# Depthwise convolution from two-row blocks on array quarters, with the residual rebuilt on TensorE at the end

**Trace summary.** How to read it: one execution, slowest core, us unless ns; L and a number is a source line. 1 busy time by engine, 2 the same in 40 slices (tenths; PEclk the granted TensorE clock), 3 DMA queues, 4 the chain that set the end, 5 groups by cost and what they waited for, 6 DMA issues and landing times.

```text
span 134.8 us, 3167 instructions
## 1 busy us (share of the span) xinstructions
PE 117.3 (87%) x1396; PEld 96.8 (72%) x1396; DVE 58.7 (44%) x155; ACT 40.2 (30%) x94; POOL 17.8 (13%) x14
## 2 busy tenths in 40 slices
PE   7998499999789999999899999999969666898830
PEld 7724432464479989898899999999959655696720
DVE  0002998359990225272900000000000998982882
ACT  3002005528996111011001110111011300777930
POOL 8922970005000000000000000000000000033000
PEclk9999955999999999999999999999999999999965
DMA  4999999999000000000999999999910000000367
GB/s 121 364 403 413 375 396 426 426 425 433 37 2 0 5 0 0 5 0 21 362 431 420 431 420 426 411 429 423 388 47 0 0 5 0 0 0 0 140 223 265
DMA packets 5373, 29.21 MB, mean 217 GB/s; under 512 B 736, under 2 KB 1280, under 8 KB 3952
## 3 DMA queue, kind: packets, MB, share of 16 engines
q1 hardware_dynamic: 5024, 28.85, 53.0%
q10 hardware_dynamic: 336, 0.16, 0.6%
HBM read 26.91 MB, written 2.10 MB: 215 GB/s over the span
## 4 chain that ended last, share of the span: by engine, by line
PE 41%; DMA 23%; DVE 20%; issue 5%; ACT 3%; SPq 3%; POOLq 1%; POOL 1%; DVEq 1%; ACTq 0%
DMA toep<-w_toep 18%; PE ps L781 9%; PE ps L651 7%; DVE toep L552 6%; PE ps L744 6%; PE ps L735 6%; PE ps L756 5%; DMA nat<-x_turned 5%; DVE arena L309 5%; PE ps L720 4%; SPq L317 3%; DVE st L557 3%; ACT toep L417 2%; PE ps L707 2%; DVE arena L303 2%
## 5 line engine op out<-in xcount | busy, mean ns | idle before, releaser
L552 DVE STREAM_TRANSPOSE toep<-nat 128x512 f32<-128x512 f32 x8 | 8.7, 1190 | 36.4 <-ACT nat L404 36.4
L781 PE MATMUL ps<-toep,x 128*64 128x128 f32 x360 | 21.3, 273 | 1.6 <-DMA toep<-w_toep 1.1
L781 PEld LDWEIGHTS ps<-toep,x 128*64 128x64 f32 x360 | 20.7, 137 | 2.0 <-DMA toep<-w_toep 1.4
L781 PE MATMUL ps<-arena,x 128*64 128x128 f32 x280 | 16.5, 273 | 0.0
L781 PEld LDWEIGHTS ps<-arena,x 128*64 128x64 f32 x280 | 16.4, 137 | 0.0
L404 ACT COPY nat<-ps 128x512 f32<-128x512 f32 x8 | 4.7, 587 | 35.8 <-PE ps L781 35.8
L355 POOL TENSOR_TENSOR gn<-gn,half 128x4 f32<-128x4 f32 x2 | 2.0, 1013 | 88.0 <-DVE gn L577 88.0
L799 PE MATMUL ps<-toep,tail 128*128 128x192 f32 (+2 forms) x44 | 8.0, 330 | 3.7 <-DVE toep L552 3.7
L651 PE MATMUL ps<-x,arena 128*64 128x512 f32 x16 | 10.5, 803 | 0.0
L707 PE MATMUL ps<-coef,arena 116*128 116x288 f32 x32 | 9.0, 421 | 1.6 <-DVE arena L309 1.6
L651 PE MATMUL ps<-nat,arena 128*64 128x512 f32 x16 | 10.4, 802 | 0.0
(11 more groups left out here) (113 smaller groups left out, 149.3 us busy)
## 6 DMA issues: line engine op xcount, KB each, us to landing
arena<-w_toep SPq DMA_DIRECT2D x4, 2240.0 KB, 16.2
toep<-w_toep SPq DMA_DIRECT2D x3, 2240.0 KB, 21.1
toep<-w_toep SPq DMA_DIRECT2D x3, 1600.0 KB, 23.4
x<-x_pix SPq DMA_DIRECT2D x8, 256.0 KB, 4.8
out<-toep SPq DMA_DIRECT2D x8, 256.0 KB, 2.2
nat<-x_turned SPq DMA_DIRECT2D x2, 512.0 KB, 7.3
arena<-c_ops SPq DMA_DIRECT2D x1, 1024.0 KB, 11.1
arena<-c_project SPq DMA_DIRECT2D x1, 512.0 KB, 8.4
```

The costliest lines, as they stand in the source:

```text
L552: nc.vector.transpose(dwt[:, :, 16 * t:16 * t + 16].rearrange("p g n -> p n g"), dw[:, :, 16 * t:16 * t + 16].rearrange("p c n -> p n c")) ...
L781: last = mm(ps[C * ch:C * ch + C, cp // 4, P * (cp % 4):P * (cp % 4) + P], rows, t[:, :, JY * (DELTA - d):JY * (DELTA - d) + JY], start=d ...
```

**Timings so far.**

| what | value |
|---|---|
| time, median of 3 runs | 136.43 us (136.03 to 138.83) |
| the profiled execution's own time | 136.54 us |
| its span in the trace | 134.8 us |
| PE busy (matmul) | 117.3 us, 87% |
| PE weight load busy | 96.8 us, 72% |
| DVE busy | 58.7 us, 44% |
| ACT busy | 40.2 us, 30% |
| moved by DMA | 29.21 MB |
| depthwise stage | 66.98 to 103.49 us |
| first GELU starts | 120.38 us |

**Computes.**

```python
# x: (8, 64, 32, 32)
def _L0_conv_ref(x, w1, b1, w2, b2, wr):
    xf = fftshift(fft2(x, norm='ortho'))
    # a 7x7 kernel for each image, from the mean magnitudes at the centre of the spectrum
    kern = _aniso_kernels(relu(center @ w1 + b1) @ w2 + b2)
    filt = conv_one(stacked_real_imag, kern)
    rr, ii = einsum('bchw,oc->bohw', real_f, wr), einsum('bchw,oc->bohw', imag_f, wr)
    return ifft2(ifftshift(complex(rr, ii)), norm='ortho').real + x

def _L1_conv_ref(x, dw_w, pw_w, gamma, beta, fc1_w, fc1_b, fc2_w, fc2_b):
    y = conv_general_dilated(x, dw_w, (1, 1), ((8, 8), (8, 8)), feature_group_count=64)  # 17x17
    y = einsum('oc,nchw->nohw', pw_w, y)
    y = (y - mean) * rsqrt(var + EPS) * gamma + beta    # mean and var of each image
    y = gelu(y)
    g = sigmoid(silu(mean_hw(y) @ fc1_w.T + fc1_b) @ fc2_w.T + fc2_b)
    return x + y * g[:, :, None, None]

out = _L1_conv_ref(_L0_conv_ref(x, ...), ...)
```

**Change tried.** The depthwise blocks hold two image rows instead of four: `x1` has 2 rows x 32 pixels x 2 channel halves on the partitions, with 24 row groups (16 and 4 of padding at either end) for each image. The roles in the matmul are exchanged: a 64x64 slice of the Toeplitz table is the stationary operand and 128 columns of `x1` (8 images by 16 groups) are the moving one, over nine offsets; four channels run on the four quarters of the array. A channel's table has 18 slots of 32 instead of 20, and two channels share 128 partitions. The first half of the tables is loaded once all operators are built, the second half once the filtering is done; no slot is used twice. `mixed` makes 64-column pieces in the new layout, and the `x` that VectorE adds comes from DRAM in that layout (`xadd`).

The transposes are done per image and interleaved with statistics. GELU reads PSUM, where before ScalarE had copied the planes to SBUF first. The residual is no longer made from `x1`: for each image TensorE multiplies an identity with `x` in the output's layout (`xres`, 2 MB from DRAM) and adds the mixing product of `u` in the same bank, after the GELU that frees the bank.

```diff
-            for cp in range(CP):
...
-                for d in range(-DELTA, DELTA + 1):
-                    for ch in range(2):
-                        rows = x1[:, CP * ch + cp, (DELTA + d) * B:(DELTA + d + GY) * B]
-                        t = toep(2 * cp + ch).rearrange("p (x s) -> p x s", s=SLOT)
-                        last = mm(ps[C * ch:C * ch + C, cp // 4, P * (cp % 4):P * (cp % 4) + P], rows,
-                                  t[:, :, JY * (DELTA - d):JY * (DELTA - d) + JY], start=d == -DELTA, stop=d == DELTA)
-                last.then_inc(ch_done, 2)
+            for t in range(STEPS_T):
...
+                if 2 * t % TGROUP == 0:
+                    pe.wait_ge(t_in[2 * t // TGROUP], 16)
                 for d in range(-DELTA, DELTA + 1):
+                    for r in range(2):
+                        for j in range(2):
+                            rows = slice(64 * r, 64 * r + 64)
+                            last = mm(ps[64 * j:64 * j + 64, 2 * (t // 4) + r, NBG * (t % 4):NBG * (t % 4) + NBG],
+                                      taps(2 * t + j)[rows, 64 * (DELTA - d):64 * (DELTA - d) + 64],
+                                      x1v[rows, 2 * t + j, :, DELTA + d:DELTA + d + GR],
+                                      start=d == -DELTA, stop=d == DELTA, skip_group_check=True)
+                last.then_inc(ch_done, 1)
...
-                for gy in range(GY):
-                    last = mm(ps[:, MIXED[b] + gy // 4, P * (gy % 4):P * (gy % 4) + P], u[:, b, P * gy:P * gy + P], wr, start=True, stop=True)
-                    if gy % 4 == 3:
+                wrv = wr.rearrange("p (h f o) -> p f h o", h=BH, f=2)
+                for g in range(GR):
+                    for f in range(2):
+                        last = mm(ps[64 * f:64 * f + 64, MIXED[b] + g // 8, 64 * (g % 8):64 * (g % 8) + 64],
+                                  u[:, b, 64 * g:64 * g + 64], wrv[:, f, :, :], start=True, stop=True)
+                    if g % 8 == 7:
                         last.then_inc(x1_psum, 1)
...
-            def residual(b, bank):
-
-                for g in range(GH):
-                    for gh in range(2):
-                        i = (DELTA + GH * gh + g) * B + b
-                        last = mm(ps[C * gh:C * gh + C, bank, P * g:P * g + P], x1[:, :, i], turn, start=True, stop=True)
-                last.then_inc(res_psum, 1)
+            def residual(i):
+
+                if i < 6:
+                    pe.wait_ge(gelu_done, i + 3)
+                else:
+                    pe.wait_ge(out_ready, i - 5)
+                bh = i % 2
+                rows = slice(C * bh, C * bh + C)
+                mm(ps[:, RES_BANK[i], :], eye, xres[:, i, :], start=True, stop=False, skip_group_check=True)
+                for jy in range(ROWS):
+                    last = mm(ps[C * jy:C * jy + C, RES_BANK[i], :], wr[rows, C * bh:C * bh + C],
+                              u[rows, i // 2, :].rearrange("p (g j x) -> p j g x", j=ROWS, x=N)[:, jy, :, :],
+                              start=False, stop=True, skip_group_check=True)
+                last.then_inc(res_psum, 1)
...
+            for b in range(6):
+                pointwise(b)
             group_mean(0)
-            pe.wait_ge(y_saved, 1)
-            pointwise(7, 0, P).then_inc(y_psum, 1)
+            pointwise(6)
             group_var(0)
-            late(2)
-            late(3)
+            pe.wait_ge(gelu_done, 1)
+            pointwise(7)
             pe.wait_ge(ve_ready, 1)
             group_mean(1)
-            late(4)
             group_var(1)
-            pe.wait_ge(y_saved, B)
+            pe.wait_ge(in_res, 16)
             fc1_product(0)
             for k in range(PAIRS):
-                if 5 + k < B:
-                    late(5 + k)
+                residual(2 * k) if k < 3 else None
...
                 fc2_product(k)
+                residual(2 * k + 1) if k < 3 else None
                 if k < PAIRS - 1:
                     fc1_product(k + 1)
+            residual(6)
+            residual(7)
...
-            for b in range(B):
-                act.wait_ge(y_stat, b + 1)
-                nc.scalar.copy(y[:, b, :], ps[:, Y_BANK[b], :]).then_inc(y_saved, 1)
-            act.wait_ge(y_saved, B)
...
-                nc.scalar.activation(y[:, b, :], y[:, b, :], ACT.Gelu, bias=gn[:, 6, b:b + 1],
+                nc.scalar.activation(y[:, b, :], ps[:, Y_BANK[b], :], ACT.Gelu, bias=gn[:, 6, b:b + 1],
...
+            def transposed(b):
+                nc.vector.transpose(dwt[:, b, :, :], dw[:, GR * b:GR * b + GR, :]).then_inc(dwt_ready, 1)
...
+                if c0 == 0:
+                    sp.wait_ge(built, len(BUILD))
+                if c0 == CH // 2:
                     sp.wait_ge(u_psum, B4)
```

More of the change, by code:

```diff
@@ L51 @@
 PAD = K // 2
-DELTA = PAD // JY
-GYP = GY + 2 * DELTA
-GH = GY // 2
+ROWS = 2
+GR = N // ROWS
+DELTA = PAD // ROWS
+GRP_PAD = GR + 2 * DELTA
 HPIX = PIX // 2
-SLOT = (2 * DELTA + 1) * JY
+SLOT = (2 * DELTA + 1) * ROWS
 TW = N * SLOT
-EDGE = 2 * N - 1
 HID = C // 8
-CP = C // 2
+CH = C // 2
+STEPS_T = C // 4
+NBG = B * GR
 TAPS2 = 64 + TAPS
@@ L67 @@
 GF = GY // 2
-SLOTS1, SLOTS2 = 21, 28
-TGROUP = 7
-TGROUPS = [(i, TGROUP) for i in range(0, SLOTS1 + SLOTS2, TGROUP)] + [(i, 5) for i in range(SLOTS1 + SLOTS2, C, 5)]
+TGROUP = 4
+TGROUPS = range(0, CH, TGROUP)
 def constants():
@@ L146, in constants, with build @@
         "project": project.reshape(P, -1), "expand": expand.reshape(HM, -1),
-        "turn": np.concatenate([
-            np.kron(np.eye(JY), np.eye(N)[::-1]).reshape(P, JY, N).transpose(0, 2, 1).reshape(P, P),
-            np.full((P, P), 1 / P)], 1),
+        "gmean": np.full((P, P), 1 / P), "eye": np.eye(P),
     }
     return {k: np.ascontiguousarray(v, dtype=np.float32) for k, v in out.items()}
-def build(nc, x, x_turned, weights, consts, out):
+def build(nc, x, x_turned, x_rows, x_out, weights, consts, out):
     ctx = ExitStack()
@@ L164, in build @@
         x0 = sb("x0", [P, GY, COLS])
-        x1 = sb("x1", [P, C, GYP * B])
-        arena = sb("arena", [P, 18432])
-        toep1 = sb("toep1", [P, SLOTS1, TW])
+        x1 = sb("x1", [P, CH, B * GRP_PAD])
+        x1v = x1[:, :, :].rearrange("p c (b g) -> p c b g", b=B)
+        xadd = sb("xadd", [P, 2, B, CH * (GR // 2)])
+        xres = sb("xres", [P, B, HPIX])
+        arena = sb("arena", [P, 11776])
+        toep1 = sb("toep1", [P, CH // 2 * TW])
         ops2 = arena[:, 0:8192].rearrange("p (g b n) -> p g b n", g=GY, b=B)
         hop = arena[:, 8192:8192 + 4 * B * HM].rearrange("p (q b m n) -> p q b m n", q=2, b=B, m=2)
-        opc_rows = arena[:, 12288:14336].rearrange("p (x n) -> p x n", x=XH)
+        opc_rows = toep1[:, 0:2048].rearrange("p (x n) -> p x n", x=XH)
         opc = opc_rows[0:OPK]
-        proj = arena[:, 14336:15360].rearrange("p (g q n) -> p g q n", g=GF, q=2)
-        mixc_rows = arena[:, 15360:15360 + GRP // 2 * JY * COEF].rearrange("p (g n) -> p g n", g=GRP // 2)
+        proj = toep1[:, 2048:3072].rearrange("p (g q n) -> p g q n", g=GF, q=2)
+        mixc_rows = toep1[:, 3072:3072 + GRP // 2 * JY * COEF].rearrange("p (g n) -> p g n", g=GRP // 2)
         mixc = mixc_rows[0:TAPS2]
-        toep2 = arena[:, 0:SLOTS2 * TW].rearrange("p (c n) -> p c n", c=SLOTS2)
+        taps1 = toep1[:, :].rearrange("p (c n) -> p c n", c=CH // 2)
+        taps2 = arena[:, 0:CH // 2 * TW].rearrange("p (c n) -> p c n", c=CH // 2)
         nat = sb("nat", [P, B4 * PIX])
         u = nat[:, :].rearrange("p (b n) -> p b n", b=B4)
[L179 to L182, removed]
+        dw = x0[:, :, :].rearrange("p g n -> p (g n)").rearrange("p (n c) -> p n c", c=CH)
+        dwt = xadd[:, :, :, :].rearrange("p k b n -> p (k b n)").rearrange("p (b g x) -> p b g x", b=B, g=GR)
+        y = x0[:, :, :]
+        yout = y
         xr = nat[:, 0:GF * COLS].rearrange("p (g n) -> p g n", g=GF)
@@ L199, in build @@
         w2, b1 = net2[:, 0:3 * TAPS2].rearrange("p (j k) -> p j k", j=3), net2[:, 3 * TAPS2:]
-        tables = sb("tables", [P, 2 * P])
-        turn, gmean = tables[:, 0:P], tables[:, P:2 * P]
+        gmean = sb("gmean", [P, P])[:, :]
+        eye = sb("eye", [P, P])[:, :]
         tail = sb("tail", [P, 3 * P + HID + 4])
@@ L230, in build @@
         t_in = [sem(f"t_in{g}") for g in range(len(TGROUPS))]
+        in_add, in_res = sem("in_add"), sem("in_res")
         out_done = sem("out_done")
@@ L254, in build @@
         bias_ready = sem("bias_ready")
-        res_psum, res_saved, out_ready = sem("res_psum"), sem("res_saved"), sem("out_ready")
+        res_psum, out_ready = sem("res_psum"), sem("out_ready")
         block = ctx.enter_context(nc.Block())
         SMALL = [(early, consts["early"]), (net1, weights["net1"]), (net2, weights["net2"])]
-        TAIL = [(expand, consts["expand"]), (tables, consts["turn"]), (tail, weights["tail"])]
+        TAIL = [(expand, consts["expand"]), (gmean, consts["gmean"]), (eye, consts["eye"]), (tail, weights["tail"])]
         def flat(t):
```

(140 more changed lines are left out.)

14 lines of the change are left out of this document (4 added, 10 removed).

**Effect.** The changed kernel takes 166.82 us (median of 4 runs, 165.63 to 167.87) against 136.77 us for the kernel before on the same chip (136.03 to 138.83). The span in the trace grew from 134.8 to 163.8 us.

A forecast was written before the change was run, and what follows sets the result against it. TensorE, table transfer almost level, bounds the depthwise stage; VectorE the stretch to first GELU; then residual, gate and store steps. 136.4 - 3.7 + 1 - 1.4 + 9.6 = 141.9, rounded to 141.5 us for gate work hidden behind residuals; range 137 to 146.

The forecast's parts named there:

- The end of the kernel: From first GELU to the end: about 24 us against 14.4 before, 9.6 lost, as no residual can start before the third GELU.
- A residual: After the third GELU: one identity product plus two half-width products, 1.7 us per image, 13.7 us for eight.
- The 0.86 us for a product in a stream: In the residuals: a full-width 512-column product, 1.10 us with its latency, was put at about 0.86 in a stream.
- 4.5 were forecast to the second group's variance: At the end: some 4.5 us from first GELU to the second group's variance, ahead of 13.7 us of residuals.
- The depthwise stage: Depthwise matmuls: 1152 instructions on four quarters instead of 640, about 32.8 us for 36.5, a gain of 3.7.
- The rate: Depthwise stage: about 28 ns per matmul instruction on four quarters, taken from the warm-up matmuls, against 56 ns before.
- Transfers no longer wait: Depthwise table loads: tables shrink from 21 to 9.4 MB, so transfers no longer wait.
- The mixing: Mixing products: twice as many, smaller matmuls, from 1.95 us an image pair to 1 us more over all four.
- The first GELU: From the depthwise stage's end to first GELU: 15.5 us instead of 16.9 by adding VectorE's pieces, a gain of 1.4.
- the old duration: Transposes between depthwise stage and first GELU: stay eight at 1.08 us each.

**Why the prediction was wrong.**

The direction was right, slower by over 2%, but 141.5 us were forecast with a range up to 146, and 166.82 were measured.

The main cause of the measured outcome: the eight residual products were moved behind the GELUs, one behind another on the path to the end, and they ran at half of TensorE's clock, 3.9 us each. With the residual products left out the kernel took 137.27 us (one run), as long as the kernel before. With the clock held up by products of zeros in TensorE's waits it took 150.0 us, and with the same residual in 128x64 products over all rows 149.7 (one run; 150.5 over four with the pointwise products split as well). The stretch behind the first GELU, where 29.7 us of the loss lie, tells the parts most cleanly: 14.4 us in the kernel before, 44.2 in the changed one, 29.3 with the residual in 128x64 products and 19.3 without the residual products. So the half clock costs some 15 us, the residuals at the full clock some 10, and the rest some 5. The 15 are rather too few, as the 128x64 run still began its residuals at the half clock: with the zeros the stretch took 30.6 us although the last two residuals ran at the half clock, so by an estimate (3.9 for 2.06 us each) it would take 26.9 at the full clock throughout, 17 less than 44.2.

- **The end of the kernel, forecast at 24 us from the first GELU, took 44.2.** This is the step that failed. Its mechanism was right in part: residuals that wait for GELUs form one chain on TensorE. What it left out is the clock. It took durations at the full clock and never asked whether TensorE would stay busy ahead of them. The granted clock fell to 0.50 at 119 us, after TensorE had worked for only 1.27 of the 4 us from 115 to 119; the kernel before worked 3.60 of the 4 us from 114 to 118, as it filled the waits with pieces of the residual, and kept its clock. Products of zeros in the changed kernel's waits kept the clock up too.
- **The clock did not come back although TensorE was busy for 33.7 of the 35 us from 126 to 161.** The mixing part of each residual uses 64 of the array's 128 rows for 1.9 of every 3.9 us. With only the identity part split into two 64-column halves the clock stayed at 0.50 and the time was 164.5 us. With the mixing part spread over all 128 rows too, the added weights being zero, the clock was back at 1.00 during the first residual. The page "TensorE: Matmul & The Clock Gate" of the Trainium skill, section "What's actually happening", says that activity releases the throttle, from how busy the array has been. The trace agrees that work raises the clock, but shows that a busy matmul row of the profile is not enough by itself: 29.81 of 30.70 us busy with products of which half used half of the rows left it down. Why the rows count is not shown.
- **A residual was put at 1.7 us at full clock; it takes 2.06.** That is 1.05 for the identity product and 1.01 for the mixing pair, measured with the clock held up. The 0.86 us for a product in a stream stands in no row that the forecast names. In the 128x64 form the last residual took 0.86 + 0.88, what the forecast had, but one behind a gate product took 1.01 + 0.86; so about half of the extra 0.3 us goes with the small product ahead, the other half with the first form of the products. It is 2.7 us over eight. At half clock the eight come to 31.2 us and not 13.7: 17.5 of the 20 us by which the end was missed, 2.7 of size and 14.8 of clock. The rest lies in the last pointwise product (2.09 us for 1.1) and the small products, which ran at the half clock too: from the first GELU to the first residual it took 6.3 us, where 4.5 were forecast to the second group's variance.
- **The depthwise stage was put at 32.8 us; it took 37.7.** The rate was right: with the second half of the table transfers left out the stage took 33.08 us, 28.7 ns per instruction. The 4.6 us more are stops of 0.97 and 2.69 us and some 1.3 us lost in 2.57 us at the half clock behind the second stop, which add up to 5.0; the last 0.3 to 0.4 us is a difference between executions. Both stops begin while the tables of the second half arrive at 428 GB/s. "Transfers no longer wait" was true of the data and missed what else shares the DMA engines. The page "Runtime: NRT & Kernel Launch" of the Trainium skill, section "Instruction fetch mechanics", says that instructions are refilled in blocks of 256 by a DMA queue of the sequencer, mostly hidden. The 128 matmul and 128 weight-load records between the two stops agree with the block. That the stops are such refills, held up behind the tables, is inferred: the queue's packets came at 69 to 70 and at 76 to 77 us, and nothing between. If they are, 3.7 us of stops in 11 are not hidden.
- **The mixing was put at 1 us more in all; the depthwise stage started 0.9 us later.** The number fits, in part by luck: the mixing products of an image pair took 2.08 us for 1.95, some 0.5 us over four, and the stage started anywhere between 66.6 and 69.9 us in executions whose code is the same up to there.
- **The first GELU was put 15.5 us behind the depthwise stage; it was 14.1.** The transposes take 0.65 to 0.7 us each and not 1.08; the forecast kept the old duration for a changed access pattern. Over eight that is some 3 us, of which 1.4 show, as transpose, pointwise product and statistic now wait for one another.

**What to carry to other kernels.**

Before moving work of TensorE to another place, look at what it filled: small pieces in the waits of a latency-bound stretch can keep the clock up for everything behind them, and a forecast of the stretch has to be made at the clock that will be granted there. When work must run at the end behind a low clock, try a form that uses all rows and columns of the array, with zero weights if need be: at the full clock it took no longer here (1.01 + 0.86 us for 1.05 + 1.01) and it brought 17 us. And where an instruction stream gets denser (28.7 ns each instead of 56), look for stops beside large transfers; putting these ahead of the stream is the obvious remedy, but no run here tried it.

**What the runs showed of the hardware.**

- Products of all-zero operands can hold the clock: with 54 zero products in the waits the granted clock stayed at 1.00 from 105 to 142 us in the execution profiled. Over the whole execution its mean was 0.930 to 0.985 in the four, so it did not stay up equally long in all.
- TensorE busy for all but 1 us of 31 us at a granted clock of 0.50 is possible, when half of that time is spent on 64-row products; the same arithmetic over 128 rows ran at 1.00 from 128.3 us on.
- Once down, the clock is not stuck: in two kernels with the residual in 128x64 products it returned within the first residual.
- The 64-row form does not pull a full clock down: six residuals of it ran at 1.00. But behind a pause of 0.8 us at 141 us the clock fell with this form, and behind one of 0.9 us at 139 and at 140 us it stayed up with the 128x64 form (one profiled execution each).
- On four quarters of the array a matmul instruction of 64 rows and 128 moving columns came each 28.7 ns over a whole stage of 1152 (the run without the second half of the tables), twice the rate of two halves (56 ns). The gain in time is small (33.1 us for 36.5), as there are 1.8 times as many instructions.
- A transpose of 128x512 fp32 elements on VectorE took 0.65 to 0.7 us with contiguous image blocks and 1.08 us with strided ones.
